# Second attention and its layer norms: fewer steps, two PSUM banks a chunk, and chunks 1 to 3 among the first spline jobs

## What was changed

The layer norm is centred by one matrix product with (identity - 1/128) instead of a mean product and a subtraction on VectorE; the square reads the centred chunk from PSUM, and a copy keeps it in SBUF. The inverse deviation is spread over the partitions by four matrix products with a broadcast column as weights, where GpSimd built a diagonal matrix and one product by ones followed. The key scales are spread in the same way. Each chunk has its own buffers and two PSUM banks. The value product moves behind the exponentials. The orders change: chunk 0 goes ahead through norm, attention and second norm, and steps of chunks 1 to 3 are placed in tables named BESIDE (job, then group) beside the spline groups of ScalarE and VectorE, and on TensorE behind the four passes of the first hidden product. A table load of ScalarE stands ahead of each change between exponential and square root.

```diff
-        def ln_mean(eng, j, c, src):
-            nc.tensor.matmul(ps[:, LN_BANKS[j][c][0], :], mean_w[:, :], chunk(src, c), start=True, stop=True)\
-                .then_inc(s_ln[j]["mean_ps"], 1)
-
         def ln_centre(eng, j, c, src):
-            eng.wait_ge(s_ln[j]["mean_ps"], c + 1)
-            nc.vector.tensor_tensor(chunk(xc, c), chunk(src, c), ps[:, LN_BANKS[j][c][0], :], ALU.subtract)\
-                .then_inc(s_ln[j]["centred"], 1)
+
+            nc.tensor.matmul(ln_bank(j, c, 0), centre_w[:, :], chunk(src, c), start=True, stop=True)\
+                .then_inc(s_ln[j]["centred_ps"], 1)
+
+        def ln_keep(eng, j, c):
+
+            eng.wait_ge(s_ln[j]["squared"], c + 1)
+            if j == 1 and c > 0:
+                ins = nc.scalar.activation(chunk(xn, c), ln_bank(j, c, 0), ACT.Copy)
+            else:
+                ins = nc.vector.tensor_copy(chunk(xn, c), ln_bank(j, c, 0))
+            ins.then_inc(s_ln[j]["kept"], 1)
+
+        def ln_sq(j, c):
+            return chunk(sq, c) if j == 0 else k1[c]
 
         def ln_square(eng, j, c):
-            eng.wait_ge(s_ln[j]["centred"], c + 1)
-            nc.scalar.activation(chunk(sq, c), chunk(xc, c), ACT.Square).then_inc(s_ln[j]["squared"], 1)
+            eng.wait_ge(s_ln[j]["centred_ps"], c + 1)
+            nc.scalar.activation(ln_sq(j, c), ln_bank(j, c, 0), ACT.Square).then_inc(s_ln[j]["squared"], 1)
 
         def ln_var(eng, j, c):
 
             eng.wait_ge(s_ln[j]["squared"], c + 1)
-            at = LN_BANKS[j][c][2]
             for m in range(CH // P):
-                ins = nc.tensor.matmul(ps[:, LN_BANKS[j][c][1], at + m:at + m + 1], chunk(sq, c)[:, m * P:(m + 1) * P], mean_w[:, 0:1],
+                ins = nc.tensor.matmul(ln_bank(j, c, 1)[:, m:m + 1], ln_sq(j, c)[:, m * P:(m + 1) * P], mean_w[:, 0:1],
                                        start=True, stop=True)
             ins.then_inc(s_ln[j]["var_ps"], 1)
 
-        def ln_sd(eng, j, c, n=1):
-
-            eng.wait_ge(s_ln[j]["var_ps"], c + n)
-            nc.scalar.activation(devs(c, n), ps[:, LN_BANKS[j][c][1], 0:n * (CH // P)], ACT.Sqrt, bias=eps[:, 0:1])\
-                .then_inc(s_ln[j]["sd"], n)
-
-        def ln_inv(eng, j, c, n=1):
-            eng.wait_ge(s_ln[j]["sd"], c + n)
-            nc.vector.reciprocal(devs(c, n), devs(c, n)).then_inc(s_ln[j]["inv"], n)
-
-        def ln_diag(eng, j, c):
+        def ln_sd(eng, j, c):
+
+            eng.wait_ge(s_ln[j]["var_ps"], c + 1)
+            nc.scalar.activation(devs(c), ln_bank(j, c, 1)[:, 0:CH // P], ACT.Sqrt, bias=eps[:, 0:1])\
+                .then_inc(s_ln[j]["sd"], 1)
+
+        def ln_inv(eng, j, c):
+            eng.wait_ge(s_ln[j]["sd"], c + 1)
+            nc.vector.reciprocal(devs(c), devs(c)).then_inc(s_ln[j]["inv"], 1)
+
+        def on_rows(out, columns):
+
+            for m in range(CH // P):
+                ins = nc.tensor.matmul(out[:, m * P:(m + 1) * P], columns[:, m:m + 1].to_broadcast([P, P]), ident,
+                                       start=True, stop=True)
+            return ins
+
+        def ln_bcast(eng, j, c):
 
             eng.wait_ge(s_ln[j]["inv"], c + 1)
-            nc.gpsimd.tensor_tensor(chunk(sq, c).rearrange("p (b n) -> p b n", n=P),
-                                    ident.unsqueeze(1).to_broadcast([P, CH // P, P]),
-                                    devs(c).unsqueeze(2).to_broadcast([P, CH // P, P]), ALU.mult).then_inc(s_ln[j]["diag"], 1)
-
-        def ln_bcast(eng, j, c):
-
-            eng.wait_ge(s_ln[j]["diag"], c + 1)
-            nc.tensor.matmul(ps[:, LN_BANKS[j][c][3], :], ones[:, :], chunk(sq, c), start=True, stop=True)\
-                .then_inc(s_ln[j]["bcast_ps"], 1)
+            on_rows(ln_bank(j, c, 1), devs(c)).then_inc(s_ln[j]["bcast_ps"], 1)
 
         def ln_scale(eng, j, c):
+            eng.wait_ge(s_ln[j]["kept"], c + 1)
             eng.wait_ge(s_ln[j]["bcast_ps"], c + 1)
-            nc.vector.tensor_tensor(chunk(xn, c), chunk(xc, c), ps[:, LN_BANKS[j][c][3], :], ALU.mult)\
+            nc.vector.tensor_tensor(chunk(xn, c), chunk(xn, c), ln_bank(j, c, 1), ALU.mult)\
                 .then_inc(s_ln[j]["done"], 1)
...
 
-            def residual(c):
+            for c in range(NC):
                 pool.wait_ge(s_ln[0]["done"], c + 1)
                 nc.gpsimd.tensor_tensor(chunk(t2, c), chunk(x, c), chunk(xn, c), ALU.add).then_inc(s_zx, 1)
-
-            def scale_diag(c):
-
-                pool.wait_ge(s_scl, c + 1)
-                nc.gpsimd.tensor_tensor(dg1[c % 2].rearrange("p (b n) -> p b n", n=P),
-                                        ident.unsqueeze(1).to_broadcast([P, 2 * BC, P]),
-                                        col[:, 2, c % 2, :].unsqueeze(2).to_broadcast([P, 2 * BC, P]), ALU.mult).then_inc(s_dg, 1)
-
-
-            for c in range(NC):
-                ln_diag(pool, 0, c)
-            residual(0)
-            residual(1)
-            scale_diag(0)
-            scale_diag(1)
-            residual(2)
-            residual(3)
-            scale_diag(2)
-            ln_diag(pool, 1, 0)
-            scale_diag(3)
-            ln_diag(pool, 1, 1)
-
-
-            for c in range(2, NC):
-                ln_diag(pool, 1, c)
...
             def relu_out(c):
+
                 act.wait_ge(s_sv, c + 1)
...
+                nc.scalar.activation(v1[c], v1[c], ACT.Relu, bias=bn[:, 3:4], scale=bn[:, 2:3]).then_inc(s_yr, 1)
+
+            def exp_table():
+                nc.scalar.activation(touch[:, 0:1], eps[:, :], ACT.Exp)
+
+            def sqrt_table():
+                nc.scalar.activation(touch[:, 1:2], eps[:, :], ACT.Sqrt)
+
+            def chunk_1_out():
+                output_out(1)
+
+            def chunk_1_result():
+                relu_out(1)
+                qk_out(2)
+
+            def chunk_1_squares():
+                ln_square(act, 1, 1)
+                ln_keep(act, 1, 1)
+                exps(2)
+
+            def chunk_1_deviation():
+                sqrt_table()
+                ln_sd(act, 1, 1)
+
+            def chunk_2_result():
+                output_out(2)
+                relu_out(2)
+                qk_out(3)
+
+            def chunk_2_squares():
+                ln_square(act, 1, 2)
+                ln_keep(act, 1, 2)
+                exps(3)
+
+            def chunk_2_deviation():
+                output_out(3)
+                sqrt_table()
+                ln_sd(act, 1, 2)
+
+            def chunk_3_result():
+                relu_out(3)
+
+            def chunk_3_squares():
+                ln_square(act, 1, 3)
+                ln_keep(act, 1, 3)
+
+            def chunk_3_deviation():
+                sqrt_table()
+                ln_sd(act, 1, 3)
+
+            ln_square(act, 0, 0)
+            ln_square(act, 0, 1)
+            ln_sd(act, 0, 0)
+            ln_square(act, 0, 2)
+            ln_sd(act, 0, 1)
             qk_out(0)
...
+            exp_table()
+            exps(0)
+            ln_square(act, 0, 3)
             output_out(0)
+            sqrt_table()
+            ln_sd(act, 0, 2)
+            relu_out(0)
             qk_out(1)
...
+            ln_sd(act, 0, 3)
+            ln_square(act, 1, 0)
+            ln_sd(act, 1, 0)
+            exp_table()
             exps(1)
...
+
+            BESIDE = {0: {0: (chunk_1_out,), 1: (chunk_1_result,), 2: (chunk_1_squares,), 3: (chunk_1_deviation,)},
+                      1: {1: (chunk_2_result,), 3: (chunk_2_squares,)},
+                      2: {1: (chunk_2_deviation,)},
+                      3: {0: (chunk_3_result,), 2: (chunk_3_squares,)},
+                      5: {2: (chunk_3_deviation,)}}
 
...
+            def centre(c):
                 pe.wait_ge(s_x1, c + 1)
...
+                ln_centre(pe, 0, c, x)
+
+            def qk(c):
 
                 pe.wait_ge(s_ln[0]["done"], c + 1)
...
+                if c == 2:
+                    pe.wait_ge(s_ln[0]["done"], 4)
+                if c == 3:
+                    pe.wait_ge(s_ln[1]["done"], 2)
+                for t in range(2):
+                    nc.tensor.matmul(l1_bank(c, t), wb[:, t * P:(t + 1) * P], chunk(xn, c), start=True, stop=True)\
+                        .then_inc(s_qkps, 1)
 
             def scores1(c):
...
                 pe.wait_ge(s_q1, 2 * c + 2)
                 for b in range(BC):
                     for m in range(2):
...
+                        ins = nc.tensor.matmul(l1_bank(c, b)[:, m * N:(m + 1) * N], q1[c][:, b * N + m * P:b * N + (m + 1) * P],
+                                               k1[c][:, b * N:(b + 1) * N], start=True, stop=True)
                     ins.then_inc(s_sc, 1)
 
+            def values(c):
+
+                pe.wait_ge(s_e, 2 * BC * (c + 1))
+                nc.tensor.matmul(l1_bank(c, 1), wvo[:, 0:P], chunk(xn, c), start=True, stop=True).then_inc(s_vps1, 1)
+
             def key_sums(c):
 
...
                 pe.wait_ge(s_eb, c + 1)
                 for b in range(BC):
                     for h in range(2):
```

(214 more changed lines are left out.)

150 lines of the change are left out of this document (26 added, 124 removed).

## What the kernel has to compute

```python
def _ln_t(v, eps=1e-05):
    m = jnp.mean(v, axis=-1, keepdims=True)
    s = jnp.var(v, axis=-1, keepdims=True)
    return (v - m) / jnp.sqrt(s + eps)
...
    q = x @ Wq + bq
    k = x @ Wk + bk
    v = x @ Wv + bv
    att = jax.nn.softmax(jnp.einsum('bmc,bnc->bmn', q, k), axis=-1)
    col = jnp.sum(att, axis=1)
    scale = col / (EPS + col)
    out = scale[..., None] * v
    y = out @ Wo + bo
    y = (y - bn_mean) * jax.lax.rsqrt(bn_var + BN_EPS) * bn_scale + bn_bias
    return jax.nn.relu(y) + x
...
    h = kan_layer(xf, grid, w1_base, w1_spline)
    out = kan_layer(h, grid, w2_base, w2_spline)
...
    x = x + _L0_conv_ref(_gn(x), ...)
    t = _to_tokens(x)
    t = t + _L1_attn_ref(_ln_t(t), ...)
    t = t + _L1_ffn_ref(_ln_t(t), ...)
```

## The kernel as it stood

| what | value |
|---|---|
| time of the kernel before, median of 3 | 508.74 us |
| the profiled execution, its own time | 509.0 us |
| its span in the profile | 507.2 us |
| VectorE (DVE) busy | 453.3 us, 89% |
| TensorE (PE) busy | 409.1 us, 81% |
| ScalarE (ACT) busy | 356.8 us, 70% |
| GpSimd (POOL) busy | 32.9 us, 6% |
| chain that ended last, by engine | DVE 44%, PE 40%, issue 7%, ACT 5% |

### One profiled run, no edit

One profiled execution on the slowest core, in us unless ns is written; L12 is line 12 of the kernel. 1 busy time (PEld: TensorE's weight loads), 2 busy tenths in 40 slices (PEclk: granted clock), 3 DMA queues, 4 the chain that ended last, 5 costly groups with the idle time before them and its releaser, 6 DMA issues.

```text
span 507.2 us, 3972 instructions
## 1 busy us (share of the span) xinstructions
PE 409.1 (81%) x1018; PEld 188.3 (37%) x1018; DVE 453.3 (89%) x576; ACT 356.8 (70%) x514; POOL 32.9 (6%) x37
## 2 busy tenths in 40 slices
PE   3999939497994799699999999755999965675564
PEld 3334525365481444244444444311444311221121
DVE  4999999653337899999999999999999999999996
ACT  1673434436458978988789878888988789877870
POOL 7000012022320200000000000000000000000000
PEclk9999968599788599799999999998899978878889
DMA  8500000000000000000000000000000000000000
GB/s 314 214 0 2 0 0 0 2 0 0 1 0 1 0 1 1 0 0 1 0 1 0 1 1 0 0 0 21 0 0 0 0 0 21 1 0 21 0 1 21
DMA packets 3200, 7.93 MB, mean 16 GB/s; under 512 B 368, under 2 KB 2672, under 8 KB 2928
## 3 DMA queue, kind: packets, MB, share of 16 engines
q1 hardware_dynamic: 2608, 7.08, 3.6%
q10 hardware_dynamic: 576, 0.66, 0.5%
HBM read 6.69 MB, written 1.05 MB: 15 GB/s over the span
## 4 chain that ended last, share of the span: by engine, by line
DVE 44%; PE 40%; issue 7%; ACT 5%; DMA 1%; DVEq 1%; POOL 0%; SPq 0%; ACTq 0%
PE ps L911 19%; PE ps L939 12%; DVE arena L1222 9%; DVE arena L1220 9%; DVE arena L1030 9%; DVE arena L1235 6%; DVE arena L1214 2%; PE ps L819 2%; PE ps L275 1%; DMA x<-in_x 1%; PE ps L316 1%; ACT x L584 1%; PE ps L782 1%; DVE arena L1026 1%; PE ps L838 1%
## 5 line engine op out<-in xcount | busy, mean ns | idle before, releaser
L939 PE MATMUL ps<-arena,w 128*128 128x512 f32 (+1 forms) x288 | 144.8, 650 | 48.5 <-DVE arena L1235 48.5
L559 ACT ACTIVATE arena<-arena 128x1024 f32<-128x1024 f32 x80 | 84.4, 1056 | 53.5 <-DVE arena L1214 50.7
L939 PEld LDWEIGHTS ps<-arena,w 128*128 128x128 f32 x288 | 54.8, 199 | 137.9 <-issue 96.6
L1222 DVE SCALAR_TENSOR_TENSOR arena<-arena,kn 128x1024 f32<-128x1024 f32 x80 | 105.2, 1315 | 0.0
L911 PE MATMUL ps<-arena,w 128*128 (+1 forms) x216 | 97.6, 615 | 6.8 <-ACT arena L625 4.4
L1235 DVE SCALAR_TENSOR_TENSOR arena<-arena 128x1024 f32 (+1 forms) x80 | 99.5, 1244 | 0.1
L1220 DVE TENSOR_TENSOR arena<-arena 128x1024 f32<-128x1024 f32 x80 | 99.5, 1243 | 0.0
L560 ACT ACTIVATE arena<-arena,kn 128x1024 f32<-128x1024 f32 x80 | 90.6, 1133 | 0.0
L584 ACT ACTIVATE x<-arena,neg_knots 128x512 f32 (+1 forms) x128 | 84.4, 707 | 0.0
L1214 DVE TENSOR_SCALAR arena<-x,kn 128x1024 f32<-128x1024 f32 x80 | 66.6, 833 | 2.2 <-ACT x L584 2.2
L911 PEld LDWEIGHTS ps<-arena,w 128*128 128x128 f32 x216 | 42.4, 197 | 61.8 <-issue 56.4
(11 more groups left out here) (163 smaller groups left out, 341.3 us busy)
## 6 DMA issues: line engine op xcount, KB each, us to landing
w<-in_w SPq DMA_DIRECT2D x2, 2304.0 KB, 13.6
x<-in_x SPq DMA_DIRECT2D x4, 256.0 KB, 5.6
out<-t SPq DMA_DIRECT2D x4, 256.0 KB, 2.2
arena<-in_wa ACTq DMA_DIRECT2D x1, 288.0 KB, 4.6
arena<-in_wb SPq DMA_DIRECT2D x1, 256.0 KB, 6.3
consts<-in_consts ACTq DMA_DIRECT2D x1, 192.0 KB, 3.7
arena<-in_consts ACTq DMA_DIRECT2D x1, 136.0 KB, 5.8
vecs<-in_vecs ACTq DMA_DIRECT2D x1, 28.0 KB, 5.0
```

The costliest lines, as they stand in the source:

```text
L559: nc.scalar.activation(outer[:, g], neg[:, g], ACT.Square).then_inc(s_uv, 1)
L939: ins = nc.tensor.matmul(out_bank(c), w2[:, m, k, :], operand(n0 + m, k), start=(m == 0 and k == 0), stop=(m == MT - 1 and k == SLOTS - 1))
L1222: nc.vector.scalar_tensor_tensor(inner[:, g], neg[:, g], kn[:, 0:1], inner[:, g], ALU.add, ALU.mult)\
```

## On the chip

The kernel now needs 3.3% more time.

The changed kernel takes 525.75 us (median of 4 runs, 524.46 to 526.45) against 508.77 us before on the same chip: ratio 1.0331, 95% interval 1.031 to 1.0352, slower by 17 us. The profiled execution took 524.46 us, the fastest of the four, with a span of 522.7 us: 15.5 us above the span before.

What follows compares the result with a forecast made beforehand. Latency was taken to bound the kernel between 97 and 166.5 us, VectorE from the first spline job on. 508.7 - 16 (earlier start) + 5.5 (steps between jobs) + 16 (waits) = 514 us, range 503 to 521.

Steps and rivals of the forecast that it cites:

- The gain at the start: Before the first spline job: chunk 0 going ahead alone brings the first clamp from 154.47 to near 138.5 us, 16 us gained.
- Steps between the jobs: VectorE between spline jobs: about 12 us of attention and norm steps against 6.5 before, 5.5 us lost.
- The three waits that it named: VectorE's waits for chunk 1's inverse deviation, chunk 3's maxima and chunk 2's deviation: about 4, 6 and 4 us.
- Inverse of chunk 1's deviation: VectorE at group 2 waits for ScalarE's deviation, computed after group 3's exponentials, squares, distances and a table load: about 4 us.
- Maxima of chunk 3 behind the first pass: VectorE waits for scores that TensorE computes only behind the hidden layer's first pass, which waits for chunk 2's result: about 6 us.
- Inverse of chunk 2's deviation: VectorE waits for chunk 2's deviation, behind a table load again on ScalarE: about 4 us.
- All other waits: VectorE's waits for the scale of chunks 1 and 2, chunk 1's scores and fuller ScalarE work: about 7 us more.
- Table loads: ScalarE: a table load of 1.28 us counted within the waits for the deviations of chunks 1 and 2.
- Waits saved against before: VectorE: 5 us of such waits in the kernel before are saved, so 21 us of new waits cost 16.
- The prediction's way to a faster kernel: ScalarE and TensorE run further ahead, VectorE's new waits are 6 us instead of 16, time 504 us; chance of faster 0.25.

## Afterwards

### Why the prediction was right or wrong

**The main cause.** The kernel is slower because VectorE, which sets the pace from the first spline job on, stands still 35.6 us after its first clamp, where it stood still 5.1 us before. The second attention and norms of chunks 1 to 3 are placed among the first six jobs, engines work in program order, and each such step that is not ready holds back the jobs. The jobs start 18.84 us earlier; the spacing of jobs 0 to 6 grows by 34.3 us, 30.4 of it waits and 3.9 the added steps themselves. 34.3 - 18.84 = 15.5 us, the difference of the spans. That the waits come from the steps between the jobs is shown by the kernel with all of them ahead of the first job: VectorE then stood still 2.8 us between the first clamps of jobs 0 and 6, not 33.4. But the first clamp came 44.8 us later, and the kernel took 529.58 us: the stretch to job 6 is 41.3 us shorter without the steps, so that they cost nearly as much when interleaved as when they stand alone. How much of the loss was in the places chosen is shown by moving three of the steps: with chunk 3's scores and norm and ScalarE's copy of chunk 2's values set earlier and no work left out, the kernel took 514.53 us, 11.2 of the 17 us back. What makes the last 5.8 us is open. One explanation is untested: that it is the order of one chunk after another, where before they went in pairs, and not the interleaving, that costs. No run has the new, shorter steps in the old order.

**The gain at the start: right, slightly low.** The prediction had 16 us from the shorter way to the first job; the trace shows the first clamp at 135.63 instead of 154.47 us, 18.84 us. In the other kernels with the same code up to there the clamp came at 135.35 to 138.32 us, a gain of 16.2 to 19.1.

**Steps between the jobs: right, slightly high.** Forecast 5.5 us more of VectorE's steps, measured 3.9.

**The three waits that it named: right in cause, right in sum partly by luck.** Inverse of chunk 1's deviation: 4 us forecast, 1.78 measured, less than half. Maxima of chunk 3 behind the first pass: 6 against 7.57. Inverse of chunk 2's deviation: 4 against 3.42. Together 14 against 12.8, as the errors cancel.

**All other waits: the step that failed.** The prediction put them in one term, "about 7 more", for the scales of chunks 1 and 2, chunk 1's scores and fuller work on ScalarE. They came to 20.7 us (35.6 less the 12.8 named and the 2.1 us that the last addition waits in both kernels). Three parts make 15.8 of it, and the other 4.9 are waits of at most 1.83 us each: 4.87 us for ScalarE's copy of chunk 2's values, placed a job later than its consumer; 3.87 + 1.01 us for chunk 2's maxima, whose scores TensorE computed largely at its low clock (granted clock 0.77 from 135 to 150 us), in 3.62 us where chunk 1's had taken 1.97 us at 127.04 us; and the whole of the end of chunk 3's norm, 1.53 + 2.78 + 1.78 = 6.1 us, whose products stand behind 32 and 8 us of the hidden and output products. The prediction did not follow TensorE past the first hidden product, and named no wait of chunk 3's norm. Moving that norm alone gave 518.87 us, 6.9 us less by the medians and 5.3 us less between jobs 0 and 6.

**Table loads: two counted, eleven made.** The prediction named a load of 1.28 us at two of the waits. After its first clamp the changed kernel loads a table 11 times, the kernel before once. With the root of chunks 1 to 3 left out, 3 loads remained and the kernel took 521.03 us: with every order as it is, the eight loads are worth 4.7 of the 17 us. The Trainium skill ("ScalarE: Activation LUTs", What ACT_TABLE_LOAD costs) gives about 1283 ns for the load and about 1380 ns for a drain, 2.66 us for a switch. The trace agrees on the load, 1.28 us; of the drain it shows nothing here: after the load at 197.40 us the next activation starts at 198.69 us, and the one before it had ended at 197.38, so a switch took 1.3 us. The measurement decides.

**Waits saved against before: 5 us forecast, 3.0 measured** (5.1 us less the 2.1 of the last addition).

**The sum.** -16 + 5.5 + 16 gave 514 us with an upper bound of 521; -18.84 + 3.9 + 30.4 is what happened in the spans. That the kernel is slower, and why, was forecast rightly; the waits were sized at little more than half, as only those seen first were worked out. The prediction's way to a faster kernel had the waits smaller than its sum, 6 us instead of 16; they were larger.

### What to carry to other kernels

Where steps of a latency-bound chain are put between the instructions of an engine that sets the pace, the gain at the start is easy to see, but each step needs its producer placed at least as early on its own engine. Go through every handed-over step on every engine, to the last, and not only to where the first jobs are done: here the last step cost 7 us at job 6, at 268 us, where the last wait that the prediction named was over at 199 us. Removed waits do not add up (moving the product behind a wait of 7.6 us gave 3.6 us, about 3 of them by the move): look for the second consumer of the late result before moving the first.

### What the runs showed of the hardware

**The same code ahead of a point, but up to 3 us apart.** All kernels but the one with all steps ahead of the first job have the changed kernel's program up to the first clamp, which came at 135.35 to 138.32 us. The products show part of why. Chunk 0's scores, TensorE, in the changed kernel and then in the kernel with three moves:

```profile
110.62 1.99 PE L823 MATMUL ps<-arena 128*128 128x256 f32 x8 [1.51 <-ACT arena L473]
```

```profile
111.63 3.68 PE L823 MATMUL ps<-arena 128*128 128x256 f32 x8 [1.51 <-ACT arena L473]
```

The granted clock was 0.86 from 112 to 124 us in the first and 0.78 in the second. In the same way one centring product took 1.10 us at 124.33 us, and 2.08 us at 173.45 us in the changed kernel, where TensorE had stood still for 9.30 us just before; from 150 to 165 us, with TensorE idle for 4.5 of 15 us, its clock was 0.54. Its two levels are 1.2 and 2.4 GHz, and these products take nearly twice as long at one time as at the other. The Trainium skill ("TensorE: Matmul & The Clock Gate", Part 1) has the clock set by how busy TensorE was shortly before, and warns that where it changes can differ from run to run; the trace agrees on both, with the numbers above.

What a doubled product costs depends on what waits for it. Chunk 2's scores, TensorE, in the changed kernel and then in the kernel with only chunk 3's scores moved, which has the same program up to there:

```profile
142.42 3.62 PE L823 MATMUL ps<-arena 128*128 128x256 f32 x8
```

```profile
143.40 1.89 PE L823 MATMUL ps<-arena 128*128 128x256 f32 x8
```

VectorE waited 3.87 + 1.01 us for them in the first and 2.08 us in the second, 2.8 us less; but in the second the inverse of chunk 1's deviation then waited 3.57 instead of 1.78 us, and job 1 started only 0.9 us nearer to job 0. The scatter of whole runs is not explained by this: the changed kernel's four runs span 2.0 us, those of the kernel with chunk 3's norm moved 0.4 us, and those of the kernel before 0.3 to 2.8 us in its four sets of runs.

**Table loads at the head of a loop.** With chunk 3's root late, ScalarE enters the loop over the later chunks with the root's table; loads then stand in the loop's body, ahead of the squares and ahead of silu, and come again in its second pass (352.13 and 355.54 us). With the norm moved earlier, neither pass has them. Only the first pass cost anything (2.78 + 1.78 us of VectorE's waits, partly for this); in the second the lag behind the kernel before stayed at 15.5 us.
